# Token attention: where the softmax sums are inverted and the output is scaled

### Which function is being tuned?

```python
B, S, D, H, hd = 16, 512, 192, 12, 16
for _ in range(N):
    q, k, v = jnp.split(h, 3, axis=-1)
    Q = split_heads(jax.nn.relu(q @ Wq + bq))
    K = split_heads(jax.nn.relu(k @ Wk + bk))
    V = split_heads(jax.nn.relu(v @ Wv + bv))
    scores = jnp.einsum('bqhd,bkhd->bhqk', Q, K) * scale
    attn = jax.nn.softmax(scores, axis=-1)
    o = jnp.einsum('bhqk,bkhd->bqhd', attn, V).reshape(B, S, D)
    t = batchnorm(h + o, g1, b1)
    h = batchnorm(t + (t @ Wf + bf), g2, b2)
```

### What was edited?

The transposes are gone. TensorE multiplies `o_raw` by a matrix `spread` that has ones in the rows of the sums (row 16 of each head), so that every row of a head in `misc` holds its head's sums. VectorE inverts all of `misc` (128x512) into `recip`. GpSimd multiplies `o_raw` by a mask `real` (one in the 16 rows of values of each head), then by `recip`, and adds the product to `h`. The statistics are taken one unit later than before, behind the first quarter instead of the last.

```diff
@@ -547,8 +547,10 @@
         max_parts = pt.sb("max_parts", [P, 2, 3, GH, TT], BF16)
         max_rows = pt.sb("max_rows", [3 * GH, SEQ], BF16)
         o_raw = pt.sb("o_raw", [P, SEQ])
-        o_norm = pt.sb("o_norm", [P, TT, GH, PAD])
-        recip = pt.sb("recip", [P, TT, GH])
+        o_norm = pt.sb("o_norm", [P, SEQ])
+        recip = pt.sb("recip", [P, SEQ])
+        spread = pt.sb("spread", [P, GH, PAD])
+        real = pt.sb("real", [P, 1])
         s_ps = pt.ps("s_ps", [P, 2, SEQ])
         st_ps = pt.ps("st_ps", [P, GH, SEQ])
         o_ps = pt.ps("o_ps", [P, SEQ])
...
@@ -631,22 +633,14 @@
                             score_row(pe, s, s, q, h)
                 turn_maxima(pe, 0, 0)
                 pe.wait_ge(k_ones_set, layer + 1)
-                pe.wait_ge(ones_set, layer + 1)
-
-                def turn_out(n, rows):
+                pe.wait_ge(spread_set, 2 * layer + 2)
+
+                def spread_sums(n, rows):
 
                     pe.wait_ge(o_copied, n + 1)
                     pe.wait_ge(rows_copied, rows)
-                    for q in range(TT):
-                        last = pe.transpose(misc[:, P * q:P * q + P], o_raw[:, P * q:P * q + P], idn[:, :])
-                    last.then_inc(o_turned, 1)
-
-                def turn_back(n):
-                    pe.wait_ge(o_normed, n + 1)
-                    for q in range(TT):
-                        last = pe.transpose(misc[:, P * q:P * q + P],
-                                            o_norm[:, q, :, :].rearrange("p h c -> p (h c)"), idn[:, :])
-                    last.then_inc(o_back, 1)
+                    pe.matmul(misc[:, :], spread[:, :, :].rearrange("p h c -> p (h c)"), o_raw[:, :],
+                              start=True, stop=True).then_inc(sums_spread, 1)
 
                 def values(s, n, t):
                     pe.wait_ge(exp_done, n * 8 + (2 * t + 2))
@@ -692,13 +686,11 @@
                             score_row(pe, s2, u + 2, t, 3)
                         if t == 0 and not first:
 
-                            pe.wait_ge(h_added, n - 1)
+                            pe.wait_ge(recip_done, n - 1)
                         if t == 0 and following:
                             turn_maxima(pe, s1, u + 1)
                         if t == 1 and not first:
-                            turn_out(n - 1, n + (2 if following else 1))
-                        if t == 2 and not first:
-                            turn_back(n - 1)
+                            spread_sums(n - 1, n + (2 if following else 1))
 
                 for s in range(SLOTS):
                     unit(s, s, 0, True, True, s == 0)
@@ -709,16 +701,15 @@
                     unit(s, (TURNS - 1) * SLOTS + s, TURNS - 1, s < SLOTS - 2, s < SLOTS - 1, False)
                 end = (layer + 1) * UNITS
                 values(SLOTS - 1, end - 1, TT - 1)
-                pe.wait_ge(h_added, end - 1)
-                turn_out(end - 1, end)
-                turn_back(end - 1)
+                pe.wait_ge(recip_done, end - 1)
+                spread_sums(end - 1, end)
 
             @block.scalar
             def _(act):
                 def copy_out(n):
 
                     act.wait_ge(pv_done, n * TT + TT)
-                    act.wait_ge(o_turned, n)
+                    act.wait_ge(o_normed, n)
                     act.activation(o_raw[:, :], o_ps[:, :], ACT.Copy).then_inc(o_copied, 1)
 
                 def copy_rows(n):
@@ -779,11 +770,29 @@
                     pool.wait_ge(own, n * 3 + 3)
                     pool.tensor_tensor(mp[:, 2, :, :], max_rest[:, :, :], mp[:, 1, :, :], ALU.subtract).then_inc(max_split, 1)
 
-                for half in range(2):
-                    split_maxima(half, half, True)
-                with pool.Fori(1, UNITS // 2) as it:
+                def normalise(u):
+                    n = layer * UNITS + u
+                    pool.wait_ge(spread_set, 2 * layer + 2)
+                    pool.wait_ge(o_copied, n + 1)
+                    pool.wait_ge(h_added, n)
+                    pool.tensor_tensor(o_norm[:, :], o_raw[:, :], real[:, :].to_broadcast([P, SEQ]), ALU.mult).then_inc(o_masked, 1)
+                    pool.wait_ge(recip_done, n + 1)
+                    pool.wait_ge(o_masked, n + 1)
+                    pool.tensor_tensor(o_norm[:, :], o_norm[:, :], recip[:, :], ALU.mult).then_inc(o_normed, 1)
+                    pool.wait_ge(o_normed, n + 1)
+                    dst = hT_u[:, bass.ds(u, 1), :].rearrange("p u t -> p (u t)")
+                    pool.tensor_tensor(dst, dst, o_norm[:, :], ALU.add).then_inc(h_added, 1)
+
+                for u in range(4):
+                    if u == 3:
+                        normalise(0)
+                    split_maxima(u % 2, u, u < 2)
+                with pool.Fori(2, UNITS // 2) as it:
                     for half in range(2):
+                        normalise(it * 2 + half - 3)
                         split_maxima(half, it * 2 + half, False)
+                for u in range(UNITS - 3, UNITS):
+                    normalise(u)
 
             @block.vector
             def _(dve):
@@ -798,22 +807,10 @@
                         dve.tensor_reduce(neg_max[:, s % 2, h, q:q + 1], s_ps[:, m % 2, :], AX.X, ALU.max,
                                           negate=True).then_inc(s_read, 1)
 
-                def normalise(n):
-                    dve.wait_ge(o_turned, n + 1)
-                    o = misc[:, :].rearrange("p (q h c) -> p q h c", q=TT, h=GH)
-                    dve.reciprocal(recip[:, :, :], o[:, :, :, HD]).then_inc(recip_done, 1)
-                    dve.wait_ge(recip_done, n + 1)
-                    dve.wait_ge(ones_set, layer + 1)
-                    dve.wait_ge(o_back, n)
-                    dve.tensor_tensor(o_norm[:, :, :, 0:HD].rearrange("p q h c -> p (q h) c"),
-                                      o[:, :, :, 0:HD].rearrange("p q h c -> p (q h) c"),
-                                      recip[:, :, :].rearrange("p q h -> p (q h)").unsqueeze(2).to_broadcast([P, TT * GH, HD]),
-                                      ALU.mult).then_inc(o_normed, 1)
-
-                def add(n, u):
-                    dve.wait_ge(o_back, n + 1)
-                    dst = hT_u[:, bass.ds(u, 1), :].rearrange("p u t -> p (u t)")
-                    dve.tensor_tensor(dst, dst, misc[:, :], ALU.add).then_inc(h_added, 1)
+                def invert(n):
+                    dve.wait_ge(sums_spread, n + 1)
+                    dve.wait_ge(o_normed, n)
+                    dve.reciprocal(recip[:, :], misc[:, :]).then_inc(recip_done, 1)
 
                 def statistics(n, u):
 
@@ -821,33 +818,33 @@
                     dve.bn_stats(stats_u[:, bass.ds(u, 1), :].rearrange("p u k -> p (u k)"),
                                  hT_u[:, bass.ds(u, 1), :].rearrange("p u t -> p (u t)")).then_inc(stats_done, 1)
 
-                dve.memset(o_norm[:, :, :, :], 0.0).then_inc(ones_set, 1)
+                units = idn[:, :].rearrange("p (h c) -> p h c", h=GH)
+                dve.tensor_copy(spread[:, :, :], units[:, :, HD:HD + 1].to_broadcast([P, GH, PAD])).then_inc(spread_set, 1)
+                dve.tensor_reduce(real[:, :], units[:, :, 0:HD], AX.XY, ALU.max).then_inc(spread_set, 1)
                 for s in range(2):
                     for q in range(TT):
                         maxima(s, s, q)
 
-                def unit(s, u, ahead, first):
+                def unit(s, u, ahead, turn):
                     n = layer * UNITS + u
                     for q in range(TT):
                         if ahead:
                             maxima(s + 2, u + 2, q)
-                        if q == 1 and not first:
-                            normalise(n - 1)
-                        if q == 2 and not first:
-                            add(n - 1, u - 1)
-                        if q == 3 and not first:
-                            statistics(n - 1, u - 1)
+                        if q == 0 and (turn or s >= 2):
+                            statistics(n - 2, u - 2)
+                        if q == 1 and (turn or s >= 1):
+                            invert(n - 1)
 
                 for s in range(SLOTS):
-                    unit(s, s, True, s == 0)
+                    unit(s, s, True, 0)
                 with dve.Fori(1, TURNS - 1) as turn:
                     for s in range(SLOTS):
-                        unit(s, turn * SLOTS + s, True, False)
+                        unit(s, turn * SLOTS + s, True, 1)
                 for s in range(SLOTS):
-                    unit(s, (TURNS - 1) * SLOTS + s, s < SLOTS - 2, False)
-                normalise(layer * UNITS + UNITS - 1)
-                add(layer * UNITS + UNITS - 1, UNITS - 1)
-                statistics(layer * UNITS + UNITS - 1, UNITS - 1)
+                    unit(s, (TURNS - 1) * SLOTS + s, s < SLOTS - 2, TURNS - 1)
+                invert(layer * UNITS + UNITS - 1)
+                for u in (UNITS - 2, UNITS - 1):
```

(7 more changed lines are left out.)

### What does the profiler show before the change?

One profiled execution on the slowest core, in us unless ns is written; L12 is line 12 of the kernel. 1 busy time (PEld: TensorE's weight loads), 2 busy tenths in 40 slices (PEclk: granted clock), 3 DMA queues, 4 the chain that ended last, 5 costly groups with the idle time before them and its releaser, 6 DMA issues. The chain is left out here.

```text
span 4830.3 us, 75042 instructions
## 1 busy us (share of the span) xinstructions
PE 4085.4 (85%) x21194; PEld 2131.2 (44%) x21194; DVE 2837.1 (59%) x5008; ACT 2157.3 (45%) x4552; POOL 1106.3 (23%) x1378
## 2 busy tenths in 40 slices
PE   4769999997599999884888869979999878999992
PEld 3323333333223333342266646634444465777772
DVE  3978888836888888546144433257778766111114
ACT  2536666634456666532166622145556530222220
POOL 5730000004700000002022210012222141444440
PEclk8879999998789999995599989989999958999996
DMA  7642222203622222000001110054444212555566
GB/s 87 175 130 79 76 76 77 71 0 91 183 74 78 76 77 79 27 0 7 2 3 49 26 36 0 3 101 81 87 81 84 54 59 68 166 166 168 169 169 190
DMA packets 464509, 389.62 MB, mean 81 GB/s; under 512 B 67453, under 2 KB 420912, under 8 KB 464368
## 3 DMA queue, kind: packets, MB, share of 16 engines
q1 hardware_dynamic: 439024, 346.98, 27.3%
q0 software_dynamic: 16896, 34.63, 3.5%
q10 hardware_dynamic: 8448, 6.29, 0.4%
HBM read 282.70 MB, written 103.83 MB: 80 GB/s over the span
## 5 line engine op out<-in xcount | busy, mean ns | idle before, releaser
L798 DVE TENSOR_REDUCE att_neg_max<-att_s_ps 128x1 f32<-128x512 f32 x1536 | 995.7, 686 | 197.4 <-PE att_s_ps L612 190.5
L740 ACT ACTIVATE att_probs<-att_st_ps 128x1024 f32<-128x1024 f32 x768 | 749.9, 1016 | 406.8 <-PE att_st_ps L675 406.8
L612 PE MATMUL att_s_ps<-main_H 96*128 96x512 bf16 x1536 | 556.2, 395 | 100.4 <-DVE att_neg_max L798 61.8
L675 PE MATMUL att_st_ps<-main_H 99*128 99x512 bf16 x1536 | 460.4, 382 | 14.0 <-issue 6.6
L656 PE MATMUL att_o_ps<-att_probs,att_v_sb 128*32 128x512 f32 x3072 | 410.9, 607 | 1.4 <-ACT att_probs L740 1.4
L612 PEld LDWEIGHTS att_s_ps<-main_H 96*128 96x128 bf16 x1536 | 132.9, 97 | 613.9 <-DVE att_neg_max L798 507.7
L773 POOL CAST att_max_parts<-att_neg_max 128x16 bf16<-128x16 f32 x96 | 19.0, 198 | 1216.0 <-DVE att_neg_max L798 1216.0
L2750 PE MATMUL slots_out_ps<-slots_w,slots_hid 128*128 128x192 f32 x1728 | 292.7, 326 | 0.0
L2809 DVE TENSOR_SCALAR slots_xT<-slots_turned_ps,slots_affine 128x256 f32<-128x256 f32 x144 | 71.7, 540 | 373.6 <-PE slots_turned_ps L2723 373.6
L2750 PEld LDWEIGHTS slots_out_ps<-slots_w,slots_hid 128*128 128x128 f32 x1728 | 279.1, 190 | 0.3 <-issue 0.3
L915 PE MATMUL dense_out_ps<-dense_staged,tok_wf 128*128 128x512 f32 x576 | 251.4, 599 | 16.0 <-ACT dense_staged L902 16.0
(11 more groups left out here) (319 smaller groups left out, 7258.5 us busy)
## 6 DMA issues: line engine op xcount, KB each, us to landing
slots_w<-in_L_ffn_w_dram SPq DMA_DIRECT2D x72, 576.0 KB, 4.2
main_H<-q_parts SPq DMA_DIRECT2D x576, 64.0 KB, 2.2
main_H<-k_parts SPq DMA_DIRECT2D x576, 64.0 KB, 2.2
sets_v_rep<-v_rows SPq DMA_DIRECT2D x256, 128.0 KB, 4.6
slots_w<-in_L_ffn_w_dram SPq DMA_DIRECT2D x72, 384.0 KB, 4.3
v_rows<-proj_v_sb SPq DMA_DIRECT2D x96, 256.0 KB, 3.2
att_v_sb<-v_rows SPq DMA_DIRECT2D x96, 256.0 KB, 2.9
q_parts<-main_H SPq DMA_DIRECT2D x96, 192.0 KB, 2.3
```

What stands on the lines that cost most here:

```text
L612: pe.matmul(s_ps[:, m % 2, :], q_sb[0:96, s, h, P * q:P * q + P], k_sb[0:96, s, h, :], start=True, stop=True).then_inc(s_done, 1)
L675: last = pe.matmul(st_ps[:, h, :], k_sb[0:ROWS, s, h, P * t:P * t + P], q_sb[0:ROWS, s, h, :], start=True, stop=True)
L740: act.activation(probs[:, t % 2, 2 * half:2 * half + 2, :], st_ps[:, 2 * half:2 * half + 2, :], ACT.Exp, scale=SCALE).then_inc(exp_done, 1)
L798: dve.tensor_reduce(neg_max[:, s % 2, h, q:q + 1], s_ps[:, m % 2, :], AX.X, ALU.max, negate=True).then_inc(s_read, 1)
```

### How long did it take before?

| | before |
|---|---|
| median of 3 runs | 4828.72 us (4823.44 to 4838.06) |
| the profiled execution's own time | 4832.13 us |
| its span in the trace | 4830.3 us |
| TensorE (PE) busy in the span | 4085.4 us (85%) |
| VectorE (DVE) busy | 2837.1 us (59%) |
| ScalarE (ACT) busy | 2157.3 us (45%) |
| GpSimd (POOL) busy | 1106.3 us (23%) |
| granted TensorE clock, mean | 0.91 of full speed |

### What was expected?

VectorE was taken to end each unit. 4829 us, plus 196 us for its added work and 38 us for two smaller terms, gives 5063 us; the stated forecast was 5058 us, range 4995 to 5110 us.

### Faster or slower?

The edit cost 6.6% of the run time.

The changed kernel took 5150.17 us (5141.43 to 5154.87), against 4831.06 us for the kernel before (median of four runs now, of three in the table ahead): a ratio of 1.066 (95% interval 1.064 to 1.067), slower by 319 us. The profiled execution after took 5141.43 us, with a span of 5139.6 us, 309 us longer than the span before.

A forecast was written before the change was run, and what follows sets the result against it.

The forecast's parts named there:

- The price of the wide reciprocal: On VectorE, a reciprocal of 512 columns grows with its columns, 6.3 ns each, and takes about 3390 ns.
- VectorE was to gain 2.04 us of work a unit: VectorE loses 1.35 us of small operations and gains the wide reciprocal: 2.04 us more a unit, 196 us over 96 units.
- GpSimd was to have room: GpSimd's three operations cost about 3 x 1.05 us, well within a unit.
- Two smaller terms: Estimates for VectorE's idle time in each unit, from moved statistics and hidden waits: net +0.4 us a unit, 38 us in all.
- the moved statistics: Statistics taken from the end of a unit leave VectorE a gap there, about 0.6 us.
- hidden waits: The long reciprocal lets TensorE run two rows ahead and hides some 0.2 us of VectorE's old idle time a unit.
- TensorE's loss and gain: TensorE loses eight transposes a unit and gains one fp32 product of 512 columns, 0.87 us; counted as no gain.
- The strongest other side: Wide reciprocal on VectorE at 0.68 us: saves 0.67 us a unit, kernel ends near 4765 us; chance of faster 0.04.

### Why the prediction named the right cost and gave too short a time

Main cause: in each unit (one sequence with four heads, 96 in all) the reciprocal of 128x512 on VectorE takes 3347 ns where a narrow one of 128x16 took 249 ns, and while it runs TensorE, which can be only two score rows ahead, idles for 1.74 us, after which its clock falls to half in about every second unit. The first costs about 175 us of the 319 us, the second about 109 us. Both figures come from the stretch between the first and the last inversion of each of the two layers, added:

| kernel | us, both layers | added by |
|---|---|---|
| before | 630.8 + 630.8 = 1261.6 | |
| changed, the inversion replaced by a scaling of the same 128x512 | 641.6 + 641.7 = 1283.3 | the rest of the change: 21.7 |
| changed, TensorE's idle stretch filled with repeated products | 729.1 + 729.1 = 1458.2 | the inversion's own time: 174.9 |
| changed | 783.4 + 784.1 = 1567.5 | the lower clock: 109.3 |

These 306 us are nearly all of the 309 us between the two spans. The filled kernel loses another 12 us outside these stretches, so the shares are good to about that.

- The price of the wide reciprocal was forecast as 3390 ns, from 249 ns for 16 and 553 ns for 64 columns. Right: it measured 3347 ns, and a half of 256 columns 1748 ns, so (3347 - 1748) / 256 = 6.2 ns a column, where other operations of VectorE on 128x512 take about 0.68 us in all. The Trainium skill's page "VectorE: DVE Perf Modes", section "First, the fixed hardware budget", says that VectorE computes a reciprocal by an iterative division with a repeat count of 8, while an addition needs one slice of its pipe. The trace agrees that it is the dearer operation: 3347 ns against 681 ns for a scaling of the same 128x512.
- VectorE was to gain 2.04 us of work a unit. Right, nearly: in a unit without a fall of the clock its busy time went from 11.91 to 13.87 us, by 1.96 us.
- GpSimd was to have room. Right: 4.4 us busy of a 15.8 us unit, and its products wait for the reciprocal.
- Two smaller terms were to add 0.4 us a unit: the moved statistics 0.6 us more idle, hidden waits 0.2 us less. Too large, and the first was no cost at all. In units without a fall of the clock VectorE's idle time went from 1.75 to 1.93 us. With the statistics put back at the end of the unit, in a kernel whose TensorE was kept busy through the reciprocal by repeated products, the time was 5035.57 us, against 5036.32 us with them moved. Moved, they leave a wait of 0.48 us at the end of the unit, but they cover one behind its first quarter instead.
- The step that failed: TensorE's loss and gain were counted as nothing, since VectorE would end the unit. The forecast let TensorE run ahead by two rows during a reciprocal of 3.4 us, and did not ask what it does when both PSUM banks are full, so the sum has no term for its clock. TensorE idles for 1.74 us, and in about every second unit the granted clock is then 0.81 in the mean and the unit takes 18.36 instead of 15.80 us: 109 us in all. With that idle stretch filled by eight repeated products the clock was 1.00 and the kernel took 5036.32 us, within 27 us of the forecast's sum of 5063 us. The Trainium skill's page "TensorE: Matmul & The Clock Gate", section "A second HAM failure mode: psum-queue depth-cycling", describes such a case: TensorE pausing between groups of products that cycle through PSUM banks, with the clock going back and forth between its two levels. The trace agrees: units at 1.00 and at 0.81 take turns.
- The strongest other side was a wide reciprocal as cheap as other operations, with an end near 4765 us. Even then the change would not have gained: with a scaling of 681 ns in its place the kernel took 4850.84 us against 4827.25 us, since VectorE's idle time rose by 0.80 us a unit while its work fell by 0.54 us, and TensorE was busy for 13.05 of the 13.92 us. Here, where two engines hand two banks back and forth, work that filled a wait was not saved by being removed.

What exactly brings a fall of the clock about stays open. It comes after one idle stretch of 1.74 us and not after the next, which looks the same; and with the reciprocal cut into two halves, where TensorE's longest idle stretch is about 0.72 us, it still came in seven units, while with the filled stretch, where the longest is about as long, it came in none.

### What carries over to other kernels?

Before spreading a value over more columns so that a layout change can be dropped, price the operation at the new width: a reciprocal on VectorE is paid by columns (6.2 ns each here). With the tokens turned onto the partitions a unit's sums are 16 columns; in the layout of the changed kernel a head's sums are one row of 512, so inverting before the spreading would still have been 512 columns (an estimate, not run). The transposes that were dropped were what made the inversion narrow. If a long operation must stand in a loop that feeds TensorE through two banks, cut it into pieces between the other work: two halves of 256 columns in its place took the kernel from 5150.17 to 4965.2 us at nearly equal work. That is still above the 4827.25 us of the kernel before. And when TensorE, busy all the time before, gets an idle stretch, look at its clock after that stretch before calling it free.

### What did the runs show of the hardware?

- An idle stretch of 1.74 us in TensorE, once in a unit, was followed in about every second unit by some 7 us at half clock. With eight products added in that place the clock stayed at 1.00. With the reciprocal in two halves, and no idle stretch above about 0.73 us, half clock for about 3 us still came in seven units.
- A reciprocal on VectorE took 249 ns for 16 columns, 1748 ns for 256 and 3347 ns for 512; a scaling of 512 columns took 681 ns.
- GpSimd's products of 128x512 took 1.04 us with the mask column repeated over the row, and 1.26 us with two full inputs.
